# Fifteen |w| chunks are read and summed in attention instead of in the output stage, and the saved activations are stored in 16 pieces instead of 8

## The diff under test

One step of six is now left without a chunk in attention, instead of one of three: 75 chunks there, and four for each tile of the output stage: 60 there. The sum of both stays 135, so each chunk of the feed-forward part stays where it was. Each store of two KB a partition replaces half of one of four KB; there are 16, after every second |w| load of pass one, and those that wait for all of them wait for 16.

```diff
-ATT_STEPS = [s for s in range(90) if s % 3 != 0]
+ATT_STEPS = [s for s in range(90) if s % 6 != 0]
 N_ATT = len(ATT_STEPS)
-OUT_PER_TILE = 5
+OUT_PER_TILE = 4
 N_OUT = OUT_PER_TILE * 15
...
-SPILL_AFTER = list(range(8, 40, 4))
+SPILL_AFTER = list(range(8, 40, 2))
...
             def spill(t):
-                i, c = divmod(t, 4)
-                e.dma_start(xt1_hbm.ap()[i, :, c * 2048:(c + 1) * 2048],
-                            BBh[:, (4 + t) * 2048:(5 + t) * 2048]
+                i, c = divmod(t, 8)
+                e.dma_start(xt1_hbm.ap()[i, :, c * 1024:(c + 1) * 1024],
+                            BBh[:, (8 + t) * 1024:(9 + t) * 1024]
                             ).then_inc(s_sp, 16)
...
             e.wait_ge(s_pe, PEC[0, NU - 1, 4])
-            e.wait_ge(s_sp, 128)
+            e.wait_ge(s_sp, 256)
...
                 if p == 0 and c == 28:
-                    e.wait_ge(s_sp, 128)
+                    e.wait_ge(s_sp, 256)
```

## The computation

```python
def _quantize(w):
    gamma = jnp.mean(jnp.abs(w))
    return jnp.clip(jnp.round(w / (gamma + EPS)), -1.0, 1.0)

def _bitlinear(x, w):
    return jnp.matmul(x, _quantize(w).T)
...
x = x + _L0_attn_ref(_layernorm(x), ...)        # 16 heads, latent q and kv, causal
h = _layernorm(x)
hidden = jax.nn.sigmoid(_bitlinear(h, w1)) * _bitlinear(h, w2)
x = x + _bitlinear(hidden, w3)                  # w1, w2: 5632 x 2048; w3: 2048 x 5632
```

## The kernel as it stood

| | before |
|---|---|
| timed runs | median 3022.68 us of 3 (2870.61 to 3265.87) |
| profiled execution | 2867.78 us; span of its slowest core 2866.2 us |
| spans of the 8 cores | 2830.7 to 2866.2 us |
| TensorE busy | 2688.1 us (94% of the span) |
| VectorE, ScalarE, GpSimd busy | 60%, 55%, 13% |
| attention steps | about 236 to 887 us; \|w\| chunks in it 254.5 to 677 us |
| output stage | about 887 to 1142 us; \|w\| chunks in it 897 to 1136 us |
| TensorE busy, granted clock, GB/s: 300 to 680 us | 97%, 1.00, 197 to 207 |
| the same, 900 to 1100 us | 96%, 0.97 to 1.00, 286 to 294 |
| the same, 1150 to 1400 us | 91%, 0.93 to 0.98, 243 to 271 |
| stores of `BBh` to `x_t1` | 8, issued 1227.2 to 1384.6 us, 7.9 us median to landing |

### One profiled run, no edit

How to read it: one execution, slowest core, us unless ns; L and a number is a source line. 1 busy time by engine, 2 the same in 40 slices (tenths; PEclk the granted TensorE clock), 3 DMA queues, 4 the chain that set the end, 5 groups by cost and what they waited for, 6 DMA issues and landing times.

```text
span 2866.2 us, 47914 instructions; the slowest of 8 cores (2830.7 to 2866.2 us)
## 1 busy us (share of the span) xinstructions
PE 2688.1 (94%) x15812; PEld 1356.8 (47%) x15812; DVE 1725.0 (60%) x2839; ACT 1575.8 (55%) x2212; POOL 382.1 (13%) x503
## 2 busy tenths in 40 slices
PE   3897999999978998799999999999999999999998
PEld 2444666666644544344444444444444444444443
DVE  4656888888763544766677773222777777752222
ACT  1456777777652544577677763333455555552332
POOL 0003333322331111011011000011100000001110
PEclk9998999999998999899999999999999999999999
DMA  8998999999999997799988968776655555565664
GB/s 207 247 226 159 206 201 203 202 200 180 195 211 278 291 283 224 219 291 273 269 272 275 279 182 260 209 220 191 202 174 175 176 177 177 177 199 178 200 202 139
DMA packets 444560, 618.50 MB, mean 216 GB/s; under 512 B 318608, under 2 KB 318608, under 8 KB 437408
## 3 DMA queue, kind: packets, MB, share of 16 engines
q1 hardware_dynamic: 399776, 454.69, 59.8%
q0 software_dynamic: 38640, 139.25, 18.6%
q10 hardware_dynamic: 5904, 21.50, 2.6%
HBM read 513.38 MB, written 37.75 MB: 192 GB/s over the span
## 4 chain that ended last, share of the span: by engine, by line
PE 76%; DMA 9%; ACT 4%; DVE 3%; issue 3%; SPq 2%; DVEq 1%; POOL 1%; ACTq 0%; POOLq 0%
PE ps L1726 33%; PE ps L1769 21%; PE ps L781 5%; DMA stg<-w_p 3%; DMA gb<-w_p 3%; PE ps L575 2%; PE ps L713 2%; PE ps L565 2%; SPq L386 2%; PE ps L664 2%; PE ps L668 1%; PE ps L621 1%; PE ps L624 1%; PE ps L681 1%; PE ps L683 1%
## 5 line engine op out<-in xcount | busy, mean ns | idle before, releaser
L1450 ACT ACTIVATE stg<-stg,cst,tcol 128x1024 int32<-128x1024 f32 x528 | 630.0, 1234 | 387.1 <-DMA stg<-w_p 384.2
L1543 DVE TENSOR_SCALAR wreg<-stg 128x1024 f16<-128x1024 int32 x528 | 359.4, 691 | 569.3 <-ACT stg L1450 488.7
L1726 PE MATMUL ps<-BBh,wreg 128*128 128x512 f16 x2816 | 643.0, 381 | 25.7 <-ACT ps L1465 17.1
L1726 PE MATMUL ps<-tb,wreg 128*128 128x512 f16 x2112 | 486.1, 379 | 0.8 <-DVE wreg L1555 0.5
L1726 PEld LDWEIGHTS ps<-BBh,wreg 128*128 128x128 f16 x2816 | 275.6, 98 | 362.5 <-issue 35.1
L1769 PE MATMUL ps<-wreg,h_lo 128*128 128x512 f16 x1792 | 388.1, 379 | 0.0
L1726 PEld LDWEIGHTS ps<-tb,wreg 128*128 128x128 f16 x2112 | 206.6, 98 | 252.2 <-issue 6.4
L1769 PEld LDWEIGHTS ps<-wreg,h_lo 128*128 128x128 f16 x1792 | 175.3, 98 | 211.4
L931 ACT ACTIVATE P<-ps,stat 128x512 bf16<-128x512 f32 x256 | 162.1, 684 | 172.5 <-DVE stat L1143 164.6
L781 PE MATMUL ps<-wo,ot 128*128 128x512 bf16 x1024 | 233.5, 387 | 17.2 <-ACT ot L956 13.5
L1769 PE MATMUL ps<-wreg,BBh 128*128 128x512 f16 x1024 | 222.3, 379 | 0.0
(11 more groups left out here) (140 smaller groups left out, 3542.1 us busy)
## 6 DMA issues: line engine op xcount, KB each, us to landing
stg<-w_p SPq DMA_DIRECT2D x528, 512.0 KB, 6.3
ga<-w_p POOLq DMA_DIRECT2D x88, 512.0 KB, 7.0
gb<-w_p SPq DMA_DIRECT2D x60, 512.0 KB, 5.2
ob<-w_p POOLq DMA_DIRECT2D x45, 512.0 KB, 10.8
xs<-x SPq DMA_DIRECT2D x16, 1024.0 KB, 9.1
gb<-w_o SPq DMA_DIRECT2D x32, 512.0 KB, 5.3
xo<-x SPq DMA_DIRECT2D x16, 1024.0 KB, 14.1
x_new<-xo SPq DMA_DIRECT2D x16, 1024.0 KB, 8.8
```

The costliest lines, as they stand in the source:

```text
L1450: e.activation(stgi[J % NSTG], stg[J % NSTG][:, :], AF.Relu, bias=cst[:, 2:3], scale=tcol[:, m:m + 1]).then_inc(s_rnd, 1)
L1543: e.tensor_scalar(dst, stgi[J % NSTG], 2.0, -1.0, op0=OP.min, op1=OP.add).then_inc(s_wq, 1)
L1726: ins = e.matmul(o, w[:, kc * 128:(kc + 1) * 128], x[:, :, kc * 128:(kc + 1) * 128], start=(fresh and kc == 0), stop=(kc == 7), skip_group ...
```

## Timing with the edit

Change in run time: +0.52%.

| | before | changed |
|---|---|---|
| median of 20 timed runs | 2864.77 us | 2881.34 us |
| changed / before | | 1.0052, 95% interval 1.0037 to 1.0067 |
| profiled execution; span of its slowest core | 2867.78; 2866.2 us | 2871.22; 2869.7 us |
| start to first exponential of attention | 248.5 us | 254.9 us |
| attention, steps 0 to 90 | 432.9 us | 451.4 us |

The change makes the kernel slower, by 0.5%, about 15 us. The rows from the stages down are means over the 8 cores of one profiled execution each, worked out from the starts and ends of the instructions named.

The account below looks back on a forecast made before the run. The prediction took TensorE to bound attention (97% busy) and the output stage (96%). Attention +3, output stage -9 and stores -2 us summed to -8 us, from the lowest timed 2870.61 and profiled 2867.78 us: 2862 us, range 2838 to 2888 us.

Parts of the forecast that it names:

- Attention at +3 us: Attention: 15 added loads and sums cost +3 us, mostly later transposed P, as nearly all 20 us of sums vanish.
- later transposed P under more DMA traffic: Attention: the reason given for most of the +3 us there, with 15 added loads of 512 KB.
- ScalarE's sums disappear in its idle time: Attention: nearly all 20 us of added sums (15 x 1.3) vanish; ScalarE idles 0.92 us even in a step with one.
- The case that the prediction gave for the other side: Attention: added sums fall on the path, five steps in a row; +20 us, nothing won elsewhere, 2888 us.
- ScalarE as the engine that gets the work: Attention and output stage: ScalarE takes the moved sums and waits for others in both, so it has idle time.
- The output stage at -9 us: Output stage: four sums a tile instead of five remove most of TensorE's 13.5 us in four waits for `ot`.
- The stores at -2 us: First pass: stores delay weight loads; smaller pieces move the same bytes, so only -2 us is counted.
- TensorE's wait of 8.4 us for VectorE: First pass: a TensorE wait that the prediction put behind weight loads delayed by the 8 stores, beside 15.4 us for ScalarE.

## Looking back

### Why the prediction was wrong

The prediction was 2862 us, 8 us faster; the change made the kernel 0.5% slower, about 15 us. It forecast a time within 2% of before at 92%, and this holds, and 2881.34 us lies in its range of 2838 to 2888 us. That is luck in part: the upper end of the range came from a case whose cause did not occur. The direction was wrong, and the step that failed is the first term of the sum, attention.

- **Attention at +3 us.** The prediction added 15 loads and 15 sums to attention and priced them at 3 us. Attention took +18.5 us (steps 0 to 90: 432.9 to 451.4 us), and this is the main cause of the outcome: 15 more loads of 512 KB travel beside the DMA transposes of P (the exponentials of a step), and these have hardly any room. With the 15 chunks left out and all else as changed, the steps took 432.1 us and the kernel 0.9956 of the time before; with 15 of the 75 loads cut to 4 KB, 438.1 us; with 15 copies of 512 KB from HBM to HBM put in that no engine waited for, 468.1 us on four cores that took 430.4 us without them. The prediction named "later transposed P under more DMA traffic" and gave no working for its 3 us; TensorE's waits for P alone grew by 10.5 us, and its busy time by 5.7 us. It had looked at ScalarE's idle time only. The queue that issues both kinds of transfer was in the same trace: a transpose took 2.9 to 4.5 us of a step of 4.8 us to issue, a load 0.6 us, and hardly any place was left for a longer transpose.
- **ScalarE's sums disappear in its idle time.** Right. With the 15 added sums left out and the loads kept, attention took 449.9 us instead of 451.4 us. The case that the prediction gave for the other side, that the sums (20 us) fall on the path, has nearly the measured size and the wrong cause.
- **ScalarE as the engine that gets the work.** The prediction counted on ScalarE's idle time. It was indeed used up, but by chunks that landed late: 30.0 us of waits on average, where before there was none. How much of the 18.5 us goes through these waits and how much through late P was not separated. Transfers that ScalarE hardly waited for (0 to 1.3 us) were enough to slow attention by themselves.
- **The output stage at -9 us.** The prediction took most of TensorE's 13.5 us of waits for `ot`, the transposed attention output that ScalarE evacuates, as the gain. The stage took -5.8 us (269.1 to 263.3 us). The wait went as forecast; the 13.5 us were those of the slowest core, whose output stage took 280.2 us. The mean over the cores was 5.7 us, and 0.2 us after. The mechanism was right and the size was read from one core.
- **The stores at -2 us.** The 16 smaller stores alone took the first pass from 546.9 to 545.0 us on four cores: the term was right, as far as one profile can tell. But the reading behind it was wrong in part. TensorE's wait of 8.4 us for VectorE, put down to loads that the stores delay, ends at about 1161 us, before the first store at 1227.2 us, and is 8.4 us on every core with either kind of store. And the first pass gained 9.6 us (548.2 to 538.6 us) in the changed kernel, 6.8 us of it in TensorE's waits for ScalarE (9.5 to 2.7 us on average), and no term stood for that. It does not come from the stores alone, and what it comes from is open.

### What to carry to other kernels

Before work is moved into an engine's idle time, look at the queue that brings its data. Where a DMA queue already feeds the critical loop, add the issue times of all that it carries in one step and compare them with the step: here a transpose of 3.80 us and two loads of 0.57 us in every three steps made 4.2 us of 4.8. That is a queue with little room, whatever the idle time of the engines, and each transfer beside it must be priced by what the others take longer. Look at the DMA engines as well: on one core their packets took 1.06 of the engines' time in these steps before the change. Whether the queue or the DMA engines set the limit was not separated. Moving the loads to another issuer doesn't take them off the DMA engines; here it made the 90 steps 106 us longer. And a size read from the slowest core is that core's, not the mean core's.

### What the runs showed of the hardware

- A DMA transpose of 128 x 2176 bf16 took 2.9 to 3.6 us to issue on SyncE's queue with no fresh weight load of 512 KB ahead of it, and 4.0 to 4.5 us with one (means by the place of the step, kernel before). With a load of 4 KB ahead of it the transposes of steps 2, 8, 14 and so on took 2.67 us, where they took 4.23 us with 512 KB.
- The same loads issued by ScalarE instead of SyncE, between the same transposes, stretched the 90 steps from 451.4 to 557.4 us: transposes landed 5.73 us after their issue instead of 2.91 us, and TensorE waited 85.6 us for them on one core instead of 10.3 us.
- TensorE's granted clock from 260 to 680 us went with its waits. It was 0.99 to 1.00 in the kernel before, where TensorE waited 19.3 us over the 90 steps, 0.98 to 0.99 in the changed one, with 31.7 us, and 0.87 to 0.93 with the loads issued by ScalarE, with 109.3 us (means of the 8 cores).
- Fifteen copies of 512 KB from HBM to HBM beside the transposes cost 37.7 us on four cores, 2.5 us each, the fall of the granted clock from 0.99 or 1.00 to 0.96 or 0.97 included; fifteen loads of the same size into SBUF, with their sums, cost 19.3 us (432.1 to 451.4 us), 1.3 us each.
